# Order of the two expert products on TensorE within a slot of a hybrid attention / expert / scan kernel

## What was changed

Within a slot, TensorE now issues the second product of chunk s - 4 before the first product of chunk s; the waits inside both functions, and the programs of all other engines, are as they were.

```diff
             def main(s):
+                for q, j in behind(s, LAG):
+                    second_product(q, j)
                 for q, j in behind(s, 0):
                     first_product(q, j)
-                for q, j in behind(s, LAG):
-                    second_product(q, j)
```

## The computation

```python
x = x + attention(_layernorm(x))       # rotary q and k, softmax, decay matrix, times v
x = x + ffn(_layernorm(x))
x = x + scan(_layernorm(x))            # 512 steps: state = tanh(state * exp(A) + bu_t)
x = x + ffn(_layernorm(x))             # same weights as the first ffn

def ffn(x):                            # 64 routed experts of 32 hidden, 8 chosen, and 2 shared of 256
    tw, ti = top_k(softmax(x @ router_w + router_b), 8); tw = tw / sum(tw)
    for e in range(64):
        routed += weight(ti, tw, e) * (silu(x @ w1[e] + b1[e]) @ w2[e] + b2[e])
    shared = sum(silu(x @ sw1[s] + sb1[s]) @ sw2[s] + sb2[s] for s in range(2))
    return routed + shared
```

## Where the time went without the edit

| | |
|---|---|
| time, median of 3 runs | 750.05 us (748.96 to 751.45) |
| profiled execution: time, span | 749.8 us, 748.0 us |
| TensorE (PE) busy, its weight loads (PEld) | 688.4 us (92%), 461.4 us |
| VectorE (DVE) busy | 556.8 us (74%) |
| ScalarE (ACT) busy | 449.5 us (60%) |
| GpSimd (POOL) busy | 252.9 us (34%) |
| mean granted TensorE clock | 0.991 |

### Its profile

The page is one execution under the profiler, slowest core; times in us unless marked ns, Lnnn a source line. Parts: engine busy times, 40 slices in busy tenths (PEclk is TensorE's granted clock), DMA queues, the critical chain, the costliest instruction groups (busy, mean ns, idle before and its releaser), DMA issues.

```text
span 748.0 us, 10293 instructions
## 1 busy us (share of the span) xinstructions
PE 688.4 (92%) x2952; PEld 461.4 (62%) x2952; DVE 556.8 (74%) x1731; ACT 449.5 (60%) x1193; POOL 252.9 (34%) x226
## 2 busy tenths in 40 slices
PE   2899998899999989899889899998989999999997
PEld 1566765667676656566556566565755557767674
DVE  2788887576878787879787877878787877676642
ACT  2354442456566667575767657666757674656563
POOL 1343521234352423233423333242323333334332
PEclk9999999899999999999999999999999999999999
DMA  9200000558291908182553729090927474558390
GB/s 317 64 1 1 1 1 2 128 112 187 60 216 37 219 4 198 40 178 62 125 115 91 149 57 197 15 225 6 205 46 163 91 152 102 129 125 191 86 226 18
DMA packets 50401, 81.18 MB, mean 109 GB/s; under 512 B 6053, under 2 KB 14761, under 8 KB 49961
## 3 DMA queue, kind: packets, MB, share of 16 engines
q1 hardware_dynamic: 50056, 79.02, 47.4%
q10 hardware_dynamic: 288, 1.51, 0.5%
HBM read 76.31 MB, written 4.19 MB: 108 GB/s over the span
## 4 chain that ended last, share of the span: by engine, by line
PE 49%; DVE 24%; ACT 15%; issue 7%; DMA 2%; POOL 1%; POOLq 0%; SPq 0%; DVEq 0%; ACTq 0%
PE bank L883 9%; DVE u L719 6%; ACT st L579 5%; ACT bank L566 5%; PE bank L899 5%; PE bank L804 5%; PE bank L900 5%; PE bank L901 5%; DVE hid L699 4%; PE bank L829 4%; PE bank L820 3%; PE bank L853 3%; DVE hid_lo L707 3%; PE bank L880 3%; PE bank L874 2%
## 5 line engine op out<-in xcount | busy, mean ns | idle before, releaser
L503 POOL TENSOR_TENSOR hid_lo<-hid,hid_hi 128x512 fp32r<-128x512 f32 x112 | 145.0, 1295 | 375.7 <-ACT hid_hi L575 375.7
L566 ACT ACTIVATE bank<-bank,b 128x512 f32<-128x512 f32 x256 | 167.0, 652 | 71.4 <-PE bank L901 69.9
L699 DVE TENSOR_TENSOR hid<-bank,spread 128x512 f32<-128x512 f32 x256 | 174.9, 684 | 45.5 <-ACT bank L566 40.3
L899 PE MATMUL bank<-xh,w1l 128*128 128x512 f32 x320 | 178.9, 559 | 3.7 <-DVE hid L699 3.5
L579 ACT ACTIVATE st<-u 128x2 f32<-128x2 f32 x512 | 104.1, 203 | 116.9 <-DVE u L719 115.6
L883 PE MATMUL bank<-hid,w 128*128 128x512 f32 x320 | 164.6, 596 | 0.0
L719 DVE SCALAR_TENSOR_TENSOR u<-st,aexp,bank 128x2 f32<-128x2 f32 x512 | 107.4, 210 | 74.1 <-ACT st L579 73.6
L900 PE MATMUL bank<-xl,w1h 128*128 128x512 f32 x320 | 126.9, 397 | 0.0
L901 PE MATMUL bank<-xh,w1h 128*128 128x512 f32 x320 | 126.7, 396 | 0.0
L575 ACT CAST hid_hi<-hid 128x512 fp32r<-128x512 f32 x160 | 97.3, 608 | 1.3 <-DVE hid L699 1.3
L899 PEld LDWEIGHTS bank<-xh,w1l 128*128 128x128 f32 x320 | 61.0, 191 | 44.4 <-DVE hid L699 19.5
(11 more groups left out here) (99 smaller groups left out, 881.3 us busy)
## 6 DMA issues: line engine op xcount, KB each, us to landing
spread<-gates SPq DMA_DIRECT2D x256, 256.0 KB, 9.0
w<-W SPq DMA_DIRECT2D x2, 1280.0 KB, 8.8
res<-X SPq DMA_DIRECT2D x8, 256.0 KB, 7.0
gates<-gateT SPq DMA_DIRECT2D x16, 128.0 KB, 2.2
gateT<-gates SPq DMA_DIRECT2D x16, 128.0 KB, 6.0
out<-res SPq DMA_DIRECT2D x8, 256.0 KB, 8.1
rope<-ropes ACTq DMA_DIRECT2D x1, 1024.0 KB, 5.6
dtab<-Dtab ACTq DMA_DIRECT2D x1, 448.0 KB, 6.5
```

The costliest lines, as they stand in the source:

```text
L503: nc.gpsimd.tensor_tensor(hid_lo[:, n % NPB], hid[:, n % NSB], hid_hi[:, n % NPB].bitcast(F32), ALU.subtract).then_inc(lo_pool, 1)
L566: nc.scalar.activation(act_out, hid_ps[n % NHP][:], ACT.Silu, bias=b1[:, j:j + 1]).then_inc(silu_ready, 1)
L699: nc.vector.tensor_tensor(hid[:, n % NSB], hid_ps[n % NHP][:], spread[:, r // GC % NGB, r % GC], ALU.mult).then_inc(gated_ready, 1)
L899: nc.tensor.matmul(first[:], w1l[:, cols], xh[q % 2][:], start=True, stop=False)
```

## Measured

Run time went up by 6.4%.

The changed kernel took 797.87 us (796.52 to 801.38) against 750.59 us for the kernel before in the same runs, a ratio of 1.064 with a 95% interval of 1.060 to 1.068: 47 us slower. It lies in the range of the forecast of 792 us (764 to 822).

What follows compares the result with a forecast made beforehand. TensorE was taken to set the pace behind the scan, stalling in a loop through ScalarE and GpSimd; two thirds of at most 63 us, 42 us, all on the path that sets the end, gave 792 us, range 764 to 822 us.

Steps and rivals of the forecast that it cites:

- The change takes one first product of slack away from every second product: On TensorE, second product s - 4 needs its operands three matmuls earlier, about 0.69 us.
- The loop closes through silu, the high part and the low part: First product s - 2, ScalarE's silu and high part, GpSimd's low part, second product s - 4, first product s: 2.58 us.
- A stall is 0.56 us: TensorE's wait per GpSimd low part: 2.58 us from last matmul to low part's end, less 2.02 us of TensorE work.
- Two thirds of 112 such stalls count: Of 63 us at most for the 112 chunks with a GpSimd low part, 42 us lengthen the kernel.
- VectorE's low parts are nearly hidden: Where VectorE makes the low part, the loop is about 0.6 us shorter and the stall nearly hidden.
- Side products only fill gaps: During the scan, transposes and router products on TensorE fill some gaps; no separate size given.
- The other side, about 745 us: Stalls only replace TensorE's later waits at the first product's banks during the scan: about 745 us; chance of faster 0.05.

## Looking back

### Why the prediction held, and where its steps missed

The main cause is the one forecast: TensorE waits for a low part before it starts the first product that feeds the next silu. Low matmuls with a GpSimd part started 48.8 us late in all with the change, against 10.8 us before, and with the low matmuls alone put back behind the first product the kernel took 763.3 us instead of 797.9. The steps:

- **The change takes one first product of slack away from every second product.** Right. The changed order with the second product one slot later (lag 5) took 765.0 us instead of 797.9: 33 of the 47 us. Outside the stretch with the scan steps that gave all of the loss back (the last jobs took 94.2 us against 94.1 before and 108.8 with the change).
- **The loop closes through silu, the high part and the low part.** Right. With only the low matmuls put behind the first product the kernel took 763.3 us, 35 us less; with only GpSimd's there, 771.6 us. TensorE's listed waits for GpSimd's low part had gone from 24.5 to 106.0 us. The high part is a link with a stall of its own: TensorE's listed waits for it went from 2.0 to 25.7 us.
- **A stall is 0.56 us.** Too small. Where a chunk with a GpSimd low part stood alone behind the scan, the loop took 3.83 us for two slots, and TensorE's own work in these two slots is 2.93 us (six first-product matmuls and three others at 0.23 us each, and an fp32 product of 0.86 us), so the stall is 0.90 us. The difference has three parts. The forecast took the listed end of the last matmul, start + 0.39 us, as the point from which both the chain and TensorE's next work count, but TensorE starts its next matmul 0.23 us after that start: 0.16 us. The chain from that listed end to the start of the low matmul was 2.65 us instead of 2.58: 0.07 us. And the matmul that had waited held the next one off for 0.34 us (695.96 to 696.30) instead of 0.23: 0.11 us. The Trainium skill, "Perfetto Trace Analysis", section "Tensor Engine Instruction (MATMUL, LD_WEIGHTS)", says that the end of a matmul in a profile is computed and that the semaphore goes up only after PSUM has acknowledged the write. The traces agree with the first, with 0.23 us between starts against 0.39 us listed; silu starts 0.43 us after the start of the last matmul (692.92 to 693.35), and no run here tells what that time is made of.
- **Two thirds of 112 such stalls count.** Right as a count: 73 of GpSimd's 112 low matmuls started over 0.2 us late with the change. But 22 had done so before, which the forecast did not take off. Outside the jobs beside the scan the count went from 1 to 30 of 42, in them from 21 to 43 of 70, and a job lost 4.1 us outside and 2.3 us in them, as the forecast had it in direction. With 0.11 us for each matmul held off behind one, the lateness went from 13.2 to 56.8 us, 44 us more, where the forecast had 42 us. That it comes so close is in part luck: the stall was taken too small, and the stalls that were there before were not subtracted. Its 42 us stood for the whole change, which cost 47 us. Longer waits for VectorE's low parts and for high parts, and shorter ones for the banks of the first product, lie in between, and no run parts them.
- **VectorE's low parts are nearly hidden.** Right outside the stretch with the scan steps, where their lateness grew by 1.1 us in six jobs. Beside the scan it grew by 4.9 us, and with GpSimd's low matmuls out of the way those of VectorE's 48 chunks still cost 8 us (771.6 against 763.3 us). VectorE makes a low part behind the gate product of a later chunk, and beside the scan behind scan steps too, so it can start later than an operation of 0.69 us alone would suggest.
- **Side products only fill gaps.** Right for this change: matmuls waited 10.9 us for the normalised operand of a transpose, against 11.7 us before, and no longer for the router's input (1.7 us before). But it does not hold once the stalls at the low matmul are gone. The order before with nothing moved but the side products, put between first and second product, took 767.1 us: 16 us more, all of it in the jobs beside the scan (420.8 against 403.4 us). There a transpose whose operand is late finds no second product ahead of it to spend the time on; the same two waits take 29.2 us instead of 13.4, and the granted clock went from 0.991 to 0.975. The lag of 5 slots gives TensorE exactly this sequence, so the 14 us that it did not return and these 16 us are one finding seen twice, and not a second part of the 47 us.
- **The other side, about 745 us.** It did not come. The first product's waits for VectorE to free its bank did shrink, from 19.5 to 6.6 us of weight loads, but the stalls at the low matmul that took their place are far longer.

The clock hides a little of the loss: two runs of the changed kernel had a mean granted clock of 0.998 and took 796.5 and 797.6 us, and one at 0.989 took 801.4 us, some 50 us more than the kernel before at a like clock (750.4 us at 0.988).

What stays open: beside the scan no run parts the stalls for the low part, those for the high part and the delays of the scan steps. Putting the low matmuls back returned 13.6 of the 22.9 us lost there, and what remained stood in waits for the high part and in front of transposes.

### What to carry to other kernels

In a software pipeline of several engines with in-order queues, swapping two products inside a slot changes the lag of one of them by a whole product; follow the operand around through the other engines and compare the time of that round trip with the work that is left on the bottleneck engine between its two ends. Count both from start to start of matmuls, and do the same for the small side products: put them behind work that is certainly ready, not behind the work that feeds the engine they wait for. When a stall has several links, making one link shorter (here 0.54 us, 112 times) returns only a part (18 us), since the next-latest operand takes over; giving the slack back returned all of the loss outside the scan, and 33 of 47 us in all. A gap that one stall covers can also hide a second cost: the side products' place cost nothing that the waits show until the stalls at the low matmul were gone, and 16 us then.

### What the runs showed of the hardware

**VectorE beside GpSimd.** With GpSimd's low part shortened in the changed order, TensorE waited about 1.05 us for VectorE's low part of chunk 2 in jobs 13 and 14, where it had not waited with the full-length one of GpSimd. The timeline there (start, us):

```profile
673.82 1.28 POOL L493 TENSOR_TENSOR gate_lo<-gateT,gate_hi 64x512 fp32r<-64x512 f32 x1
674.15 1.50 DVE L707 TENSOR_TENSOR hid_lo<-hid,hid_hi 128x512 fp32r<-128x512 f32 x1
...
676.18 0.68 DVE L707 TENSOR_TENSOR hid_lo<-hid,hid_hi 128x512 fp32r<-128x512 f32 x1
```

The same operation takes 0.68 us with GpSimd idle and 1.50 us when it starts while GpSimd runs a two-input operation; it then ends 0.55 us after GpSimd's has ended (675.65 against 675.10). Its mean was 883 ns before, 745 ns with the change and 797 ns with the shortened low part, so part of what a faster GpSimd brings is lost again where its next operation meets VectorE. The Trainium skill, "Trainium Architecture — The Big Picture", section "What this means for kernel authors", says that VectorE and GpSimd contend for a shared pair of SBUF ports by an exclusive lock. The row agrees in that VectorE ends after GpSimd, but 0.55 us behind it is less than the 0.68 us of a whole operation, and no run here separates the lock from another way of waiting.

**TensorE's clock.** In the order before with the side products between, the clock fell to its lower level (0.50) eight times beside the scan, each time in or right behind 1.3 to 2.8 us in which TensorE stood idle at a transpose, and matmuls of 512 columns then started 0.43 us apart instead of 0.23. Runs of that same kernel took 767 us at a mean clock of 0.975 and 761.6 us at 0.987, so differences of this size between kernels are read beside their clocks.
